# Expert rows of a top-2 mixture: weighted on chip and added into DRAM by accumulating indirect DMAs

**Profile.** The page is one execution under the profiler, slowest core; times in us unless marked ns, Lnnn a source line. Parts: engine busy times, 40 slices in busy tenths (PEclk is TensorE's granted clock), DMA queues, the critical chain, the costliest instruction groups (busy, mean ns, idle before and its releaser), DMA issues.

```text
span 483.1 us, 9689 instructions
## 1 busy us (share of the span) xinstructions
PE 420.1 (87%) x3025; PEld 380.3 (79%) x3025; DVE 324.7 (67%) x906; ACT 297.6 (62%) x961; POOL 226.2 (47%) x286
## 2 busy tenths in 40 slices
PE   4699999999999999999999999782399999999700
PEld 3698888988988988988888888571299999999600
DVE  2567867778888788788787675753066667666414
ACT  3378777677677677676676765520276667666413
POOL 4313524434654654653652442625126556556632
PEclk9999999999999999999999999885599999999955
DMA  6990000000100000000000010051613344310045
GB/s 188 220 254 6 22 1 2 23 12 12 30 29 13 28 27 20 18 27 11 11 24 12 13 33 1 16 154 37 184 37 111 104 115 117 112 50 22 23 119 160
DMA packets 44117, 28.96 MB, mean 60 GB/s; under 512 B 2957, under 2 KB 41115, under 8 KB 44080
## 3 DMA queue, kind: packets, MB, share of 16 engines
q1 hardware_dynamic: 41472, 24.30, 19.2%
q0 software_dynamic: 2304, 4.20, 2.7%
q10 hardware_dynamic: 304, 0.01, 0.0%
HBM read 17.46 MB, written 11.57 MB: 60 GB/s over the span
## 4 chain that ended last, share of the span: by engine, by line
PE 60%; issue 12%; POOL 8%; DVE 7%; DMA 7%; ACT 4%; SPq 1%; POOLq 0%; DVEq 0%
PE sc L774 18%; PE pxb L774 10%; PE q L774 10%; PE yb L774 9%; PE tr L863 5%; POOL y_tokens L569 4%; DMA y_tokens<-ye,row_i 3%; PE sc L850 2%; ACT probs L659 2%; POOL hid L564 2%; DVE neg_max L1133 1%; DMA y_pick<-y_tokens 1%; DVE px L1084 1%; DMA wkv_sb<-in_L_xattn_Wkv_dram 1%; DVE probs_t L1084 1%
## 5 line engine op out<-in xcount | busy, mean ns | idle before, releaser
L659 ACT ACTIVATE probs<-sc,neg_max 128x128 f32<-128x128 f32 x256 | 90.7, 367 | 72.4 <-DVE neg_max L1133 72.4
L487 POOL TENSOR_TENSOR probs<-probs,rsums 128x512 f32<-128x512 f32 x64 | 66.5, 1039 | 76.0 <-DVE rsums L1138 75.9
L774 PE MATMUL sc<-XT,q 128*128 128x128 f32 x768 | 99.6, 280 | 0.0
L774 PEld LDWEIGHTS sc<-XT,q 128*128 128x128 f32 x768 | 90.6, 191 | 7.7
L774 PE MATMUL pxb<-probs_t,X 128*128 128x512 f32 x192 | 56.9, 405 | 3.5 <-DVE probs_t L1084 3.4
L1084 DVE TENSOR_TENSOR px<-pxb,px 128x512 fp32r<-128x512 f32 x64 | 43.9, 685 | 22.6 <-ACT px L672 22.5
L774 PE MATMUL q<-XT,A 128*128 128x256 f32 x360 | 56.5, 295 | 0.2 <-DVE XT L1084 0.2
L774 PE MATMUL yb<-px,Bw 128*128 128x256 f32 x384 | 55.7, 287 | 0.4 <-DVE px L1084 0.3
L659 ACT ACTIVATION_READ_ACCUMULATOR probs<-sc,neg_max 128x1 f32 x256 | 52.0, 203 | 0.0
L1133 DVE TENSOR_REDUCE neg_max<-sc 128x4 f32<-128x512 f32 x64 | 44.1, 689 | 10.3 <-PE sc L774 9.0
L774 PEld LDWEIGHTS yb<-px,Bw 128*128 128x128 f32 x384 | 49.8, 193 | 1.1 <-DVE px L1084 1.0
(11 more groups left out here) (183 smaller groups left out, 768.4 us busy)
## 6 DMA issues: line engine op xcount, KB each, us to landing
x_slots<-empty SPq DMA_DIRECT2D x1, 2580.0 KB, 20.8
xe<-x_slots SPq DMA_DIRECT2D x8, 322.5 KB, 3.1
y_tokens<-empty SPq DMA_DIRECT2D x1, 2048.0 KB, 26.0
ew<-in_L_ffn_wi_gate_dram SPq DMA_DIRECT2D x8, 256.0 KB, 3.6
ew<-in_L_ffn_wi_up_dram SPq DMA_DIRECT2D x8, 256.0 KB, 4.0
ew<-in_L_ffn_wo_dram SPq DMA_DIRECT2D x8, 256.0 KB, 4.4
y_pick<-y_tokens SPq DMA_DIRECT2D x8, 256.0 KB, 5.0
tok<-in_ctx_dram SPq DMA_DIRECT2D x8, 128.0 KB
```

The lines of the kernel that those rows point to most:

```text
L487: pool.tensor_tensor(probs[:, i % 2], probs[:, i % 2], rsums[:, i % 2].unsqueeze(2).broadcast_to((P, PAIRS, P)), ALU.mult).then_inc(norm_d ...
L659: act.activation(probs[:, r, j], sc_bank[r][:, j * P:(j + 1) * P], ACT.Exp, bias=neg_max[:, r, j:j + 1], accum_out=sums[:, r, j:j + 1]).th ...
L774: mm = pe.matmul(o, w(a), v(b), start=start and t == 0, stop=stop and t == 2, **kw)
```

**Old kernel.**

| what | value |
|---|---|
| median of 3 runs | 484.88 us (483.61 to 485.66) |
| span of the profiled execution | 483.1 us |
| PE busy, share of the span | 420.1 us, 87% |
| DVE busy | 324.7 us, 67% |
| ACT busy | 297.6 us, 62% |
| POOL busy | 226.2 us, 47% |
| share of the chain that ended last: PE, issue, POOL, DVE, DMA | 60%, 12%, 8%, 7%, 7% |

**Computes.**

```python
def _moe_forward(x, gate_w, wi_gate, wi_up, wo):       # N = 2048 tokens, D = 128, F = 512, E = 8
    ...
    capacity = max(int(N / E * CAPACITY_FACTOR), 1)     # 320
    router_probs = softmax(x_flat @ gate_w.T)
    top_k_probs, top_k_idx = jax.lax.top_k(router_probs, TOP_K)          # TOP_K = 2
    top_k_probs = top_k_probs / jnp.sum(top_k_probs, axis=-1, keepdims=True)
    for k in range(TOP_K):
        eid, ew = top_k_idx[:, k], top_k_probs[:, k]
        # pos: how many earlier tokens chose this expert as their k-th
        valid = pos < capacity
        disp = zeros((E, capacity, D)).at[eid, pos_c].add(where(valid, x_flat, 0.0))
        gate = silu(einsum('ecd,efd->ecf', disp, wi_gate))
        up = einsum('ecd,efd->ecf', disp, wi_up)
        expert_out = einsum('ecf,edf->ecd', gate * up, wo)
        out = out + where(valid, ew * expert_out[eid, pos_c], 0.0)
    return out

x = x + tanh(g_xattn[0]) * xattn(ctx_1024, layernorm(x), mask, ...)
x = x + tanh(g_ffn[0]) * _moe_forward(layernorm(x), gate_w, wi_gate, wi_up, wo)
```

**Modification.** Each row in x_slots gets two more floats, the token's two weights already multiplied by tanh of the gate. The expert stage picks the weight that belongs to the row's choice and multiplies it in where the row is copied from PSUM to SBUF. The residual x1 is stored into the first 2,048 rows of one DRAM tensor, sums_of; the indirect DMAs of the expert stage go there too, with compute_op add, so that DRAM holds the final sum. Empty slots are sent to 640 spare rows, one for each row of an expert, behind the tokens. y_tokens, its fill of 2 MB, the load of x1, and the loading back and combining at the end are gone; one DMA copies the 2,048 rows from sums_of to the output.

```diff
--- before
+++ after
@@ -34,7 +34,8 @@
 PAIRS = 4
 GT = GB * S
 TC = GT // P
-ROW = D + 1
+NUMBER, WEIGHT = D, D + 1
+ROW = WEIGHT + TOP_K
 EMPTY = float(1 << 22)
 FC = F // P
 SC = ROWS // P
...
@@ -70,8 +71,8 @@
         x_flat = x.rearrange("b s d -> (b s) d")
         out_flat = out.rearrange("b s d -> (b s) d")
         x_slots = nc.dram_tensor("x_slots", (SLOTS, ROW), F32).ap()
-        y_tokens = nc.dram_tensor("y_tokens", (TOP_K * N, D), F32).ap()
-        x1_tokens = nc.dram_tensor("x1_tokens", (N, D), F32).ap()
+
+        sums_of = nc.dram_tensor("sums_of_tokens", (N + ROWS, D), F32).ap()
         ident = sb("ident", [P, P])
...
@@ -164,13 +169,6 @@
             sb("rest_of_px", [P, px_bytes - bytes_of(used)], U8, third)
             ewt = sb("ewt", [P, 2, 3, 2, FC, P], F32R, third)
             ew = sb("ew", [P, 2, 3, FC, P], F32, third)
-            x1_all = sb("x1_all", [P, NT, D], F32, third)
-        with ExitStack() as fourth:
-            y_pick = sb("y_pick", [P, TOP_K, NT, D], F32, fourth)
-            part = sb("part", [P, NT, D], F32, fourth)
-            scaled = sb("scaled", [P, NT, D], F32, fourth)
-            final = sb("final", [P, NT, D], F32, fourth)
-
         sc_bank = [bank("sc0"), bank("sc1")]
         tr_bank = bank("tr")
         px_bank = bank("pxb")
...
@@ -319,11 +315,11 @@
             load_resid(0, 0)
             load_resid(1, 1)
-            sp.wait_ge(empty_ready, 2)
+            sp.wait_ge(empty_ready, 3)
             sp.dma_start(x_slots.rearrange("(c p) d -> p c d", p=P),
                          empty[:].unsqueeze(1).broadcast_to((P, SLOTS // P, ROW))).then_inc(slots_empty, 16)
-            sp.dma_start(y_tokens.rearrange("(c p) d -> p c d", p=P),
-                         empty[:, 0:D].unsqueeze(1).broadcast_to((P, TOP_K * NT, D))).then_inc(slots_empty, 16)
+            sp.dma_start(sums_of[N:N + ROWS].rearrange("(c p) d -> p c d", p=P),
+                         empty[:, 0:D].unsqueeze(1).broadcast_to((P, SC, D))).then_inc(slots_empty, 16)
             for n in range(2, 5):
...
@@ -334,7 +330,7 @@
             def store_x1(n, p):
                 sp.wait_ge(x1_done, n + 1)
-                sp.dma_start(x1_tokens[n * GT:(n + 1) * GT, :].rearrange("(c p) d -> p c d", p=P), x1[:, p]
+                sp.dma_start(sums_of[n * GT:(n + 1) * GT, :].rearrange("(c p) d -> p c d", p=P), x1[:, p]
                              ).then_inc(x1_stored[p], 16)
             for n in range(2, NG):
...
@@ -372,10 +368,6 @@
                 sp.wait_ge(scattered[p], 16 * TOP_K * NT // 2)
             load_inputs(0, 0)
             load_inputs(1, 1)
-            for p in range(2):
-                sp.wait_ge(x1_stored[p], NG // 2 * 16)
-            sp.dma_start(x1_all[:], x1_tokens.rearrange("(c p) d -> p c d", p=P)).then_inc(in_x1, 16)
-
             def next_expert(e, p):
                 sp.wait_ge(turned, e * TURNS + TURNS)
                 load_expert(e + 2, p)
...
@@ -388,19 +380,9 @@
             sp.wait_ge(y_sent, 16 * SC * E)
-            for r in range(4):
-                for k in range(TOP_K):
-                    row = k * N + r * 512
-                    sp.dma_start(y_pick[:, k, 4 * r:4 * r + 4], y_tokens[row:row + 512, :].rearrange(
-                        "(c p) d -> p c d", p=P)).then_inc(picked[r], 16)
-            for r in range(4):
-                if r < 3:
-                    sp.wait_ge(final_done, r + 1)
-                else:
-                    sp.wait_ge(last_quarter_done, 1)
-                sp.dma_start(out_flat[r * 512:(r + 1) * 512, :].rearrange("(c p) d -> p c d", p=P),
-                             final[:, 4 * r:4 * r + 4]).then_inc(stored, 16)
-            sp.wait_ge(stored, 64)
+            sp.dma_start(out_flat.rearrange("(p c) d -> p (c d)", p=P),
+                         sums_of[0:N].rearrange("(p c) d -> p (c d)", p=P)).then_inc(stored, 16)
+            sp.wait_ge(stored, 16)
         @block.gpsimd
...
@@ -433,19 +415,24 @@
             pool.wait_ge(const_step, count[0])
             const(pool.memset(ones[:], 1.0))
             pool.memset(empty[:, 0:D], 0.0).then_inc(empty_ready, 1)
-            pool.memset(empty[:, D:ROW], EMPTY).then_inc(empty_ready, 1)
+            pool.memset(empty[:, NUMBER:WEIGHT], EMPTY).then_inc(empty_ready, 1)
+            pool.memset(empty[:, WEIGHT:ROW], 0.0).then_inc(empty_ready, 1)
             const(pool.memset(counts[:], 0.0))
             const(pool.memset(minus_half[:], -0.5))
             const(pool.iota(iota_i[:], [[1, E]], base=0, channel_multiplier=0))
             const(pool.iota(token_i[:], [[P, NT]], base=0, channel_multiplier=1))
             for k in range(TC * TOP_K):
                 const(pool.memset(k_offset[:, k:k + 1], float(k % TOP_K * CAP)))
-            const(pool.memset(row_offset[:], 0.0))
+            const(pool.iota(spare_i[:], [[P, SC]], base=N, channel_multiplier=1))
+            const(pool.memset(is_second[:], 0.0))
+            const(pool.memset(is_first[:], 1.0))
             pool.wait_ge(const_step, count[0])
-            const(pool.affine_select(out=row_offset[:], in_=row_offset[:], compare_op=ALU.is_gt, fill=float(N),
+            const(pool.affine_select(out=is_second[:], in_=is_second[:], compare_op=ALU.is_gt, fill=1.0,
                                      base=CAP, pattern=[[-P, SC]], channel_multiplier=-1))
-            pool.wait_ge(const_step, count[0])
+            const(pool.affine_select(out=is_first[:], in_=is_first[:], compare_op=ALU.is_gt, fill=0.0,
+                                     base=CAP, pattern=[[-P, SC]], channel_multiplier=-1))
+            const(pool.tensor_copy(spare[:], spare_i[:]))
             const(pool.tensor_copy(token_f[:], token_i[:]))
             const(pool.tensor_copy(iota_e[:], iota_i[:]))
             pool.wait_ge(const_step, count[0])
...
@@ -499,7 +486,7 @@
                 pool.wait_ge(xn_free, n + 1)
                 apart(pool)
-                pool.tensor_copy(xn[:, p, :, D], token_f[:, bass.ds(n * TC, TC)]).then_inc(xn_done, 1)
+                pool.tensor_copy(xn[:, p, :, NUMBER], token_f[:, bass.ds(n * TC, TC)]).then_inc(xn_done, 1)
             def count_tokens(n):
                 pool.wait_ge(pos_done, n + 1)
...
@@ -507,13 +494,11 @@
                     pool.tensor_tensor(counts[:], counts[:], onehot[:, TOP_K * c:TOP_K * (c + 1), :].rearrange(
                         "p k e -> p (k e)"), ALU.add).then_inc(counts_step, 1)
                     pool.wait_ge(counts_step, n * TC + c + 2)
-                pool.wait_ge(wts_done, n + 1)
-                apart(pool)
-                pool.tensor_copy(wts_all[:, bass.ds(n * TC, TC), :], wts_g[:]).then_inc(wts_kept, 1)
             def scatter(n, p, k):
                 if k == 0:
                     pool.wait_ge(slot_done, n + 1)
+                    pool.wait_ge(wts_done, n + 1)
                     apart(pool)
                 for c in range(TC):
                     i = TOP_K * c + k
...
@@ -566,9 +551,9 @@
             def send_rows(e, p, c):
-                pool.indirect_dma_start(y_tokens, bass.IndirectOffsetOnAxis(row_i[:, p, c:c + 1], 0),
-                                        ye[:, p, c], None, bounds_check=TOP_K * N - 1, oob_is_err=False
-                                        ).then_inc(y_sent, 16)
+                pool.indirect_dma_start(sums_of, bass.IndirectOffsetOnAxis(row_i[:, p, c:c + 1], 0),
+                                        ye[:, p, c], None, bounds_check=N + ROWS - 1, oob_is_err=True,
+                                        compute_op=ALU.add).then_inc(y_sent, 16)
             def send_piece(e, p, piece):
                 pool.wait_ge(rows_done, e + 1)
...
@@ -590,17 +575,12 @@
                 if not first:
                     send_piece(e - 1, 1 - p, 1)
+            for p in range(2):
+                pool.wait_ge(x1_stored[p], NG // 2 * 16)
             experts(pool, expert)
             pool.wait_ge(y_sent, (E - 1) * 16 * SC)
             send_piece(E - 1, 1, 0)
             send_piece(E - 1, 1, 1)
-
-            for r in range(3):
-                quarter = slice(4 * r, 4 * r + 4)
-                pool.wait_ge(first_part_done, 4 * r + 4)
-                pool.wait_ge(second_part_done, 4 * r + 4)
-                pool.tensor_tensor(final[:, quarter], part[:, quarter], scaled[:, quarter], ALU.add
-                                   ).then_inc(final_done, 1)
         @block.scalar
...
@@ -757,13 +737,6 @@
             experts(act, expert)
             hid_round(E - 1, UNITS - 1)
             copy_yet(E - 1, 1)
-
-            act.wait_ge(wts_kept, NG + 1)
-            for r in range(4):
-                act.wait_ge(picked[r], 16 * TOP_K)
-                for c in range(4 * r, 4 * r + 4):
-                    act.activation(scaled[:, c], y_pick[:, 1, c], ACT.Copy, scale=wts_all[:, c, 1:2]
-                                   ).then_inc(second_part_done, 1)
         @block.tensor
...
@@ -1217,8 +1190,8 @@
```

(49 more changed lines are left out.)

**Effect.** The edit cost 2.3% of the run time.

The change made the kernel slower: 496.29 us (median of 4 runs, 494.67 to 497.27) against 485.09 us before in the same session, a ratio of 1.0234, 95% interval 1.0209 to 1.0259. The profiled execution has a span of 494.3 us, 11.2 us more than the 483.1 us of before.

The account below looks back on a forecast made before the run. The prediction took the tail, where nothing is left to hide behind, as the gain, and the expert stage's period as unchanged: 484.9 - 7 (tail) + 1.5 (later landings) = 479.4 us, range 474 to 485.

Parts of the forecast that it names:

- The hold of GpSimd: Expert stage: each send holds GpSimd 0.97 us, as before; a longer hold appears only in the strongest way to a slower kernel.
- The landing: Accumulating sends land later by 0.5 to 1 us, paid before the last expert's sends and before the copy, 1.5 us in all.
- the slack: Expert stage: GpSimd is free 1.88 us per 13.57 us period, so a landing up to 1.9 us slower costs nothing there.
- a later landing is paid at the end: At the end, slower landing is paid twice, ahead of the last expert's sends and of the copy: 1.5 us in all.
- The tail: After the last send lands: an 8.3 us copy and about 2.5 us of closing replace 17.8 us, 7 us less.
- The way to a slower kernel: Expert stage: 1 us more per send, five outgrowing 1.88 us by 3.1 us per period, about 506 us; slower had chance 0.11.
- The smaller fill, the dropped load of x1 and the weights: Fill and load lie under other work, no gain counted; the weights on VectorE ride on a copy already there.

**Why the prediction was wrong.**

The forecast was 479.4 us, faster than before, with a range of 474 to 485 us. The kernel took 496.29 us, 2.3% slower. The main cause is the add itself: the same kernel with plain sends in place of accumulating ones took 471.66 us, so the add costs 24.6 us (without it the output is not the sum, but all other work is the same); put alone on the kernel before, it took that from 484.84 to 507.81 us. With the add a send holds GpSimd 1.59 us in place of 0.98 and lands later, and both delay GpSimd's parts of the hidden rows, for which TensorE waited 17.5 us in place of 3.4.

- **The hold of GpSimd was taken as unchanged; this is the step that failed.** The prediction let each send keep its 0.97 us and named a longer one only as the strongest way to a slower kernel. Measured were 1,588 ns on average (982 ns before, 981 ns in the kernel after without the add). The queue shows 144 packets per accumulating send and 32 per plain one (worked out from 6,784 and 2,304 packets in all, with 32 for each of the 32 scatters into x_slots), whether or not rows are skipped. The Trainium skill, "DMA: Bandwidth & Descriptors", section "SWDGE vs HWDGE vs iDMA", says that GpSimd builds descriptors in software and that only it can issue a DMA that accumulates; that more packets go with a longer hold agrees with it, though no run here varied the packets alone.

- **The longer hold reaches TensorE.** Two sends stand ahead of three parts of the hidden rows, and TensorE waits for these parts. They came 1.16 us later in each period. With the landing taken off the path (odd experts adding into a second tensor, the wait behind the parts) the period was 14.73 us, 1.16 us above the 13.57 us of before, and the kernel took 484.68 us.

- **The landing was undersized, and the slack was not all there for it.** The prediction allowed 1.9 us of later landing at no cost in each period and put the landing at 0.5 to 1 us more, an estimate that no row gave. Measured was 3.36 us after the start of the last send in the quiet tail (2.16 before), 1.2 us more. In the stage the median is 3.3 us (2.3 before), but the last send of an expert, the one that is waited for, landed after 4.4 to 4.6 us in four of seven cases. In these four SyncE had issued the next loads 0.9 to 1.0 us behind the send; where they came 1.9 us behind or not at all it took 3.2 to 3.5 us. In the kernel before they came 1.7 to 1.8 us behind the send, which landed after 2.1 to 2.3 us in four of five cases. Of the 2.1 us of slack the 1.16 us by which the third to fifth sends ran later took over half. So the next expert's first part, released by ScalarE before, was mostly released by the landing; with the wait for it behind the parts, and no wait ahead of the last expert's sends, the kernel was 11.6 us faster. The Trainium skill, "DMA: Bandwidth & Descriptors", section "Anatomy of one DMA — SWDGE (gpsimd) path", fits 2.0 us plus the bytes at 436 GB/s, an estimate of 2.15 us for 64 KB. The last plain send agrees with it (2.15 us); the last accumulating one, at 3.3 us, does not.

- **That a later landing is paid at the end was right, and the wait can't just go.** The prediction paid it ahead of the last expert's sends and ahead of the copy. GpSimd waits for expert e-2's rows to land before it sends those of e-1; this frees the row buffers, as before, and now it also keeps apart two experts that add to the same token. The Trainium skill, "DMA: Bandwidth & Descriptors", section "Rules for kernel authors", says that an accumulate reads its destination and writes it later, and that another write in between is lost. No run here let two such adds to one row overlap.

- **The tail was the right gain, and too small a one.** It was priced at 7 us, from a copy of 8.3 us and 2.5 us of closing. The copy of 1,024 KB from DRAM to DRAM landed in 5.0 us, 205 KB per us, and the end came 0.4 us later; the tail, from SyncE's first instruction behind the last landing to the end of the span, went from 17.8 to 5.4 us, 12.4 us less. With plain sends in place of the accumulating ones, the rest of the change gained 13.2 us in time (471.66 against 484.84 us).

- **The way to a slower kernel that the prediction named was the right one, but its sum was not.** It supposed 1 us more per send and gave 506 us. Measured were 0.6 us more per send. With that its sum is about 490 us (five times 0.6 less the 1.88 us in which it had GpSimd free, 1.1 us in each of seven periods, and 3 us at the end), and with the tail as measured about 485. The kernel took 496.29 us, because the slack did not stand against all five sends: the two ahead of the three parts had none, and the later landing took up the rest.

- **The smaller fill, the dropped load of x1 and the weights moved little,** as forecast: of the 13.2 us that all but the add gained, the tail has 12.4. Nor did the spare rows, which the prediction did not price: with the rows of empty slots skipped again the kernel took 494.94 us, and the intervals of the two overlap.

Half of what the add costs is a matter of order: with GpSimd making all four parts of an expert first and only then sending, and with the same 40 accumulating sends, the kernel took 484.19 us, and TensorE's waits for these parts fell from 17.5 to 4.5 us. That is the time of the kernel before. The gain of about 12 us in the tail is then spent again: the last send starts 10.6 us later than before (473.75 against 463.13 us) and lands about 1 us later. Of these 10.6 us, 5.1 are there at the first send, which now stands behind the parts (370.70 against 365.62); six periods give 2.8 (84.0 against 81.2), the last expert's five sends 2.3, and the wait ahead of them 0.4.

**What to carry to other kernels.**

Price an accumulating indirect DMA as another instruction than a plain one: here 1.56 us of GpSimd in place of 0.97, and 3.3 us from its start to its landing in place of 2.3 (medians), up to 4.7 where loads were issued behind it. Then look at what stands behind the send in the issuing engine's order, and which wait its landing ends: a shorter tail is gained once (12.4 us here), a longer send and a later landing are paid in every round (2.7 us on average on a period of 13.6 us, from 81.2 to 97.2 us for six). Work that the bottleneck engine waits for goes ahead of such sends.

**What the runs showed of the hardware that was not expected.**

- An accumulating send of 128 rows of 512 bytes had 144 packets in the queue's record, a plain one 32, and skipping rows changed the bytes (4.76 to 4.23 MB) but not the packets (6,784).
- The landing of an accumulating send took 3.2 to 3.5 us, and 4.4 to 4.7 us for five sends of the stage beside SyncE's loads of the next rows and weights. Plain sends took 2.1 to 2.3 us mostly, and up to 3.5 us.
- TensorE lost clock behind its longer waits. Two stretches of the kernel after; columns: the stretch, its length, busy us (instructions) of TensorE, its weight loads, VectorE, ScalarE and GpSimd, granted clock, DMA share, GB/s.

```profile
405.00:410.00 5.00, 5.00 (x38) 4.98 (x38) 3.95 (x12) 3.93 (x11) 3.98 (x3) 1.00 0.28 27
...
420.00:425.00 5.00, 5.00 (x29) 4.97 (x28) 2.14 (x4) 1.89 (x5) 3.18 (x3) 0.72 0.13 11
```

The second follows a wait of TensorE of 2.37 us for GpSimd's part, which ended at 419.21.

```profile
419.21 1.01 PE L747 MATMUL pxb<-hid,ewt 128*128 128x320 f32 x3 [2.37 <-POOL hid L549]
```

In the second stretch TensorE is busy throughout and does 29 matmuls where it did 38, at a mean granted clock of 0.72, between its levels of 2.4 and 1.2 GHz. The kernel before was granted 1.00 from 366 to 461 us. Most such waits left the clock alone (1.00 from 380 to 414 us), and from 366 to 461 us the mean was 0.98, so this is a small part of the loss; what decides when it falls stays open here.
